# Decoder layer on one core: the order of a two-sided clamp on GpSimd, and context matmuls in pairs of key tiles

## The chip, the cores and the metric

One Trainium2 chip (trn2), one of its cores. The metric is the device time of one execution in microseconds (us). All work, eight batches of a decoder layer, is one launch.

## The reference, cut to what matters

A batch is 256 rows of width 256. Each goes through causal self-attention (16 heads of width 16), cross-attention over 1601 context rows of width 64 (16 heads), and a feed-forward layer whose activations are rounded and clamped to 8-bit range.

```python
x = x + attn(layernorm(x))                      # 16 heads, causal
# cross-attention, per head: q_r, k_r and kv_rope come from folded weights
scores = einsum('bhsr,bhlr->bhsl', q_r, k_r)    # s = 256 queries, l = 1601 keys
attn   = softmax(scores, axis=-1)
ctx_c  = einsum('bhsl,bld->bhsd', attn, kv_rope)
x = x + (project ctx_c)
# feed-forward
scale = maximum(max(abs(x), axis=-1), EPS) / 127.0
xq = clip(round(x / scale), -128.0, 127.0) * scale
h = sigmoid(xq @ Wg) * (xq @ Wu)
x = x + bitlinear(h, w_down)                    # clamps h in the same way
```

## The kernel before

The instruction streams of the engines are written out by hand and meet at semaphores. The main loop runs over 8 batches `b`, 4 query groups `q` (4 heads each, 1024 query columns in two halves of 512) and 13 key tiles `t` (128 keys, the last 65). I call (q, t) a step; a batch has 52 of them, numbered n = 13q + t.

In a step TensorE (PE) computes the scores of key tile t for both halves (lines 1378 and 1379, two matmuls each into `p_sc`). ScalarE (ACT) takes their exponential into `probs` (line 873) and signals `p_ready`. The next step's scores of a half wait for that signal, since `p_sc` has one bank per half. `probs` is a ring of 6 tiles. GpSimd (POOL) and VectorE (DVE) add the tiles up in `acc`.

Two more kinds of PE work are placed in the steps by tables:

- *Context matmuls* (`context`, line 1388): the values `kv` times `probs`, one pair per key tile, one matmul of the pair into output partitions 0 to 63 and one into 64 to 127 (64 columns of the array each). `PV_AT` says in which step which tiles' pairs are issued; (-1, 9) is tile 9 of the query group before. They sum up in one bank, `p_pv`, which ACT empties in step 2 (`pv_evac`). In step 2 PE also multiplies `acc` with ones (`total`, line 1397, again a pair of 64 columns each).
- *Chunks* (`chunk`, line 1361): 32 matmuls per query group of 402 keys that give the next group's score maxima, through a ring of 3 banks `p_mx` which DVE empties by a reduction each (line 1080). `CHUNK_PLAN` gives for each step how many come after the first half's scores, after the second half's, and after the context matmuls. Behind the last chunk DVE takes `nmax` and PE transposes it in step 11 (`max_rows`, line 1368).

Behind these the step issues *side work*: self-attention of the next batch (`a_side`) and feed-forward of the batch before (`d_side`), by step number. Of self-attention, `s0` to `s11` are score blocks (lines 1201 and 1202), all into one bank, so `s4` must wait for `e3`, ACT's exponentials of `s3` (line 737), which ACT issues behind the exponentials of the main loop. `t0` to `t11` are transposes (line 1210). Three score blocks stand in the very step in which ACT handles the block before: `s4` in (1,4), `s7` in (1,9), `s10` in (2,1). `s2` stands in (1,1), a step behind `e1`.

Of the feed-forward, POOL scales, rounds and clamps: `xq` (lines 657 and 660, in (1,3)), `h0` and `h1` (lines 665 and 667, in (3,4) and (3,7)). ACT turns the result into bf16 (line 832), and PE transposes it (`hT0`, `hT1`, line 1331) in (3,7) and (3,9), then multiplies (`dn0`, `dn1`, line 1339).

```python
M_BANKS = 3
SUM_AT = 2
S_AT = (10, 12, 14, 16, 17, 19, 21, 22, 24, 26, 27, 29)
T_LAG = 3
```

Of the kernel before, what the change touches and what calls it, by code (L numbers as in the profile page):

```python
# [26 lines left out]
ALU = mybir.AluOpType  # L27
# [14 lines left out]
NK = (L + P - 1) // P  # L42
# [8 lines left out]
MAGIC = 12582912.0  # L51
# [5 lines left out]
CH_AT = (0, 400, 800, L - CH)  # L57
RING = 6

PV_AT = {1: ((-1, 9), (-1, 10), (-1, 11), (-1, 12)), 4: ((0, 0), (0, 1), (0, 2)), 7: ((0, 3), (0, 4), (0, 5)), 10: ((0, 6), (0, 7), (0, 8))}  # L60
SUM_AT = 2

NPC = 32

CHUNK_PLAN = {1: (0, 0, 2), 2: (1, 1, 1), 3: (1, 1, 1), 4: (1, 1, 2), 5: (1, 1, 1), 6: (1, 1, 1), 7: (1, 1, 2), 8: (1, 1, 1), 9: (1, 1, 1), 10: (1, 1, 2)}
PIECES = {}
_c = 0
for _t, _places in CHUNK_PLAN.items():  # L70
    PIECES[_t] = []
# [138 lines left out]
def at(sem, b, n):  # L210

    return (b + LEAD) * PER[sem.name] + n


def decoder(nc, x, ctx_kv, wq, wk, wv, wo, Wq, w_kc_q, w_kc_kv, W_qr, W_kr, Wo, w_gate, w_up, w_down, cos_t, sin_t, out):
    with ExitStack() as ctx:  # L216
        def sb(name, shape, dt=F32):
            return ctx.enter_context(nc.sbuf_tensor(name, shape, dt))
# [4 lines left out]
        def sem(name, per=0):  # L223
            if per:
                PER[name] = per
                counted.append(made := ctx.enter_context(nc.semaphore(name)))
                return made
            return ctx.enter_context(nc.semaphore(name))
# [53 lines left out]
        xn3 = sb("xn3", [P, TT, DM])  # L282
# [26 lines left out]
        hb = [lent[:, i * FF:(i + 1) * FF] for i in range(TT)]  # L309
# [7 lines left out]
        f_set = [(probs[:, 0, :], probs[:, 1, 0:256], probs[:, 1, 256:832]),  # L317
                 (f_room[:, 0:1024], f_room[:, 1024:1280], f_room[:, 1280:1856])]
        f_wq = [[w[:, 256 * a:256 * a + 256] for a in range(2)] for w, _, _ in f_set]
        f_kcq = [[w[:, 512 + 192 * a:704 + 192 * a] for a in range(2)] for w, _, _ in f_set]  # L320
        f_kckv = [[(w[:, 896 + 64 * a:960 + 64 * a]) for a in range(2)] for w, _, _ in f_set]
        f_wqr = [[w[:, 128 * a:128 * a + 128].rearrange("p (t r) -> p t r", t=2) for a in range(2)] for _, w, _ in f_set]
        f_wo = [[w[:, 256 * a:256 * a + 256].rearrange("p (t k) -> p t k", t=2) for a in range(2)] for _, _, w in f_set]
# [50 lines left out]
        f_chain, f_mult, f_xq, f_th, f_hq, f_hs = sem("f_chain", 19), sem("f_mult", 4), sem("f_xq", 1), sem("f_th"), sem("f_hq", 2), sem("f_hs", 3)  # L374
# [28 lines left out]
        def batches(eng, one):  # L403

            for b in range(NB):
                one(b, b % 2)
# [122 lines left out]
        def _(pool):  # L529
# [27 lines left out]
            def rstd(b, k):  # L557

                pool.wait_ge(ln_aggr[k], at(ln_aggr[k], b, 1))
                pool.wait_ge(ln_rstd[k], at(ln_rstd[k], b, 0))  # L560
                pool.tensor_scalar_add(ln_ve[k][:, :], ln_mv[k][:, :, 1], LN_EPS).then_inc(ln_veps[k], 1)  # L561
                pool.wait_ge(ln_veps[k], at(ln_veps[k], b, 1))
                pool.wait_ge(ln_done[k], at(ln_done[k], b, 0))
                pool.tensor_tensor(ln_rs[k][:, :], ln_ve[k][:, :], negp[:, :], ALU.pow).then_inc(ln_rstd[k], 1)
                pool.wait_ge(ln_rstd[k], at(ln_rstd[k], b, 1))
                for tt in range(TT):
                    ins = pool.tensor_scalar(ln_nb[k][:, tt:tt + 1], ln_mv[k][:, tt, 0:1], ln_rs[k][:, tt:tt + 1], -1.0, ALU.mult, ALU.mult)
                ins.then_inc(ln_bias[k], 1)
# [82 lines left out]
            def d_side(b, bp, name):  # L651
                if name == "lnf":
                    rstd(b, "f")
                if name == "xq":
                    pool.wait_ge(f_chain, at(f_chain, b, 3))
                    for tt in range(TT):
                        pool.tensor_scalar(xn3[:, tt, :], xn3[:, tt, :], f_s[:, 8 * tt + 1:8 * tt + 2], MAGIC, ALU.mult, ALU.add).then_inc(f_mult, 1)  # L657
                    for tt in range(TT):
                        pool.wait_ge(f_mult, at(f_mult, b, 1 + tt))
                        ins = pool.tensor_scalar(xn3[:, tt, :], xn3[:, tt, :], MAGIC - 128.0, MAGIC + 127.0, ALU.max, ALU.min)  # L660
                    ins.then_inc(f_xq, 1)
                if name in ("h0", "h1"):
                    tt = int(name[1:])
                    pool.wait_ge(f_chain, at(f_chain, b, HS_LINK[tt] + 5))
                    pool.tensor_scalar(hb[tt], hb[tt], f_s[:, 8 * tt + 6:8 * tt + 7], MAGIC, ALU.mult, ALU.add).then_inc(f_mult, 1)  # L665
                    pool.wait_ge(f_mult, at(f_mult, b, 3 + tt))
                    pool.tensor_scalar(hb[tt], hb[tt], MAGIC - 128.0, MAGIC + 127.0, ALU.max, ALU.min).then_inc(f_hq, 1)  # L667

            def step(b, bp, q, t):
                nb, nq = (b, q + 1) if q < NQ - 1 else (b + 1, 0)  # L670
                if t == 1 and not (last(b) and q == NQ - 1):
                    q_copy_high(nb, nq)
                if t - 1 in POOL_ADDS:
                    add(b, q, t - 1)

                if (q, t) == (0, 7) and not first(b):
                    normalise(b - 1, NQ - 1)
                if t == 0 and q >= 2:
                    normalise(b, q - 2)
                if (q, t) == (0, 0) and not first(b):  # L680
                    normalise(b - 1, NQ - 2)
                n = q * NK + t
                for name in D_POOL.get(n, ()) if not first(b) else ():
                    d_side(b - 1, 1 - bp, name)
                for name in A_POOL.get(n, ()) if not last(b) else ():
                    a_side(b + 1, 1 - bp, name)
                if n in ROPE_AT and not last(b):
                    rope(b + 1, 1 - bp, ROPE_AT[n])
# [17 lines left out]
            for name in D_LAST_POOL:  # L706
                d_side(NB - 1, 1, name)
# [484 lines left out]
        def _(pe):  # L1192
# [161 lines left out]
            def chunk(b, bp, q, c):  # L1354
                r, k = divmod(c, 4)
                if c == 0:
                    pe.wait_ge(m_out[M_BANK["qp", b, q]], M_NTH["qp", b, q])
                    pe.wait_ge(side_out[A_BANK["k3"]], a_at(b, "k3"))
                if M_NTH["mx", b, q, c] > 1:
                    pe.wait_ge(m_out[M_BANK["mx", b, q, c]], M_NTH["mx", b, q, c] - 1)  # L1360
                pe.matmul(m_bank("mx", b, q, c)[:, 0:CH], Q1[q % 2][:, r * P:(r + 1) * P], K1[bp][:, CH_AT[k]:CH_AT[k] + CH],  # L1361
                          start=True, stop=True).then_inc(m_full[M_BANK["mx", b, q, c]], 1)
# [18 lines left out]
            def context(b, bp, q, t):  # L1381
                if t == 0:
                    pe.wait_ge(pv_out, at(pv_out, b, q))
                for s in range(2):
                    pe.wait_ge(p_ready[s], at(p_ready[s], b, q * NK + t + 1))
                m = tile_rows(t)
                for s in range(2):
                    ins = pe.matmul(p_pv[s * DC:(s + 1) * DC, :], kv[bp][0:m, t, 0:DC], probs[0:m, slot(b, q, t), s * QC:(s + 1) * QC],  # L1388
                                    start=t == 0, stop=t == NK - 1, skip_group_check=True)
                ins.then_inc(pv_done, 1)  # L1390
# [10 lines left out]
            def step(b, bp, q, t):  # L1401
# [7 lines left out]
                for s in range(2):  # L1409
                    score_half(b, bp, q, t, s)  # L1410
                    if has_next:
                        for c in pieces[s]:
                            chunk(nb, nbp, nq, c)
                for back, tile in PV_AT.get(t, ()):
                    if back == 0:
# [19 lines left out]
            for n, name in enumerate(("wq", "wk", "wv")):  # L1435
                if n >= 2:
                    pe.wait_ge(wt_out, n - 1)
                for kt in range(KT):
                    for t in range(2):
                        ins = pe.transpose(p_side[:, n % 2, kt * DM + t * P:kt * DM + (t + 1) * P],  # L1440
                                           small_w[name][:, t, kt * P:(kt + 1) * P], ident[:, :])
                ins.then_inc(wt_full, 1)
            for n in range(2):
                pe.wait_ge(wt_out, 2 + n)
                for gg in range(2):
                    g = 2 * n + gg
                    for t in range(2):
                        ins = pe.transpose(p_side[:, (3 + n) % 2, gg * DM + t * P:gg * DM + (t + 1) * P],
                                           small_wo[:, t, 4 * g:4 * g + 4, :].rearrange("p h d -> p (h d)"), ident[:, :])
# [88 lines left out]
                        step(b, bp, q, t)  # L1538

            batches(pe, batch)  # L1540
            for _, t in PV_AT[1]:
                context(NB - 1, 1, NQ - 1, t)
            total(NB - 1, NQ - 1)
            for name in D_LAST_PE:
# [34 lines left out]
```

## Time and profile before

| | us |
|---|---|
| median of 3 runs | 1722.52 (1722.33 to 1724.34) |
| the profiled execution | 1723.03 |
| its span, first to last instruction | 1721.3 |

The profile is of one execution, so sums are made against 1723.03 us, of which 1.7 us lie outside the span. The mean granted clock of TensorE was 0.973 of full speed. The profile's rows have a start time, a duration, an engine, a line of the kernel and a form; an idle time in square brackets names what ended it. Two things need care. A PE matmul's duration overlaps the next one's, so what a matmul costs is the distance from its start to the next start. And a row marked x12 holds twelve instructions; an fp32 context matmul shows as two, so a pair counts 4.

### The profile page before, as it was taken

How to read it: one execution, taken by the hardware profiler on the slowest of the kernel's cores; microseconds unless marked ns; L12 is line 12 of the kernel's file. 1: busy time of each engine (PE TensorE's matmuls, PEld its weight loads, DVE VectorE, ACT ScalarE, POOL GpSimd, SP SyncE). 2: the span in 40 equal slices, each digit the busy share in tenths (PEclk: the TensorE clock that was granted, in tenths of full speed). 3: DMA queues.
4: the chain of work that ended last, by engine and by line, in shares of the span. 5: the costliest groups of instructions: out<-in, count | busy, mean ns of one | idle time of the engine just before them, and what ended most of it. 6: DMA issues, size and time to landing. Idle time of an engine off the chain costs nothing. (4 is left out here: it accounts for less than half of the span.)

```text
span 1721.3 us, 23881 instructions
## 1 busy us (share of the span) xinstructions
PE 1592.8 (93%) x7916; PEld 989.3 (57%) x7930; DVE 954.1 (55%) x1847; ACT 884.9 (51%) x1994; POOL 1146.8 (67%) x1003
## 2 busy tenths in 40 slices
PE   5988999999999999999999999999999999999974
PEld 3555666666665666566655666566655666565532
DVE  5214465656566465656566565656566566656522
ACT  2551455555655455545555455545655465545532
POOL 2120696669757786769667787769667876766663
PEclk9896899999999999999999999999999999999996
DMA  7220000000000000000000000000000000000000
GB/s 175 87 59 1 0 8 23 8 7 1 7 23 13 7 8 23 7 14 7 1 23 13 7 7 22 7 14 7 1 23 13 7 7 7 8 13 8 7 19 6
DMA packets 59477, 30.15 MB, mean 18 GB/s; under 512 B 39644, under 2 KB 55004, under 8 KB 59356
## 3 DMA queue, kind: packets, MB, share of 16 engines
q1 hardware_dynamic: 59356, 28.63, 6.2%
q8 instruction: 65, 1.06, 0.2%
q14 instruction: 56, 0.46, 0.1%
HBM read 26.12 MB, written 2.23 MB: 16 GB/s over the span
## 5 line engine op out<-in xcount | busy, mean ns | idle before, releaser
L1080 DVE TENSOR_REDUCE pmax<-p_mx 128x1 f32<-128x402 f32 x1024 | 546.7, 570 | 396.1 <-PE p_mx L1361 380.9
L639 POOL TENSOR_TENSOR acc<-acc,probs 128x512 f32<-128x512 f32 x512 | 638.5, 1277 | 92.1 <-ACT probs L873 89.8
L873 ACT ACTIVATE probs<-p_sc 128x512 f32<-128x512 f32 (+1 forms) x832 | 470.3, 599 | 406.6 <-PE p_sc L1379 402.8
L1388 PE MATMUL p_pv<-probs,kv 128*64 128x512 f32 (+1 forms) x1664 | 386.4, 601 | 0.0
L1378 PE MATMUL p_sc<-Q,K 128*128 128x512 f32 (+1 forms) x832 | 369.7, 444 | 12.3 <-ACT probs L873 10.1
L1361 PE MATMUL p_mx<-K,Q 128*128 128x402 f32 x1024 | 331.2, 373 | 13.0 <-DVE pmax L1080 9.5
L1379 PE MATMUL p_sc<-Q,K 128*128 128x512 f32 (+1 forms) x832 | 329.8, 396 | 0.0
L1361 PEld LDWEIGHTS p_mx<-K,Q 128*128 128x128 f32 x1024 | 185.7, 191 | 184.7 <-issue 109.2
L1388 PEld LDWEIGHTS p_pv<-probs,kv 128*64 128x64 f32 (+1 forms) x1664 | 108.3, 137 | 207.7 <-issue 182.7
L608 POOL TENSOR_TENSOR ps<-ps,s_inv 128x512 f32<-128x512 f32 x96 | 119.6, 1246 | 148.0 <-DVE s_inv L989 147.6
L1378 PEld LDWEIGHTS p_sc<-Q,K 128*128 128x128 f32 (+1 forms) x832 | 154.3, 185 | 74.8 <-ACT probs L873 34.0
L1379 PEld LDWEIGHTS p_sc<-Q,K 128*128 128x128 f32 (+1 forms) x832 | 155.0, 186 | 8.5
L1100 DVE TENSOR_TENSOR acc<-acc,probs 128x1024 f32<-128x1024 f32 (+1 forms) x96 | 131.8, 1373 | 18.5 <-POOL acc L639 14.6
L1201 PE MATMUL p_side<-kTs,qm 128*128 128x256 f32 (+1 forms) x512 | 119.8, 349 | 19.0 <-ACT ps L737 17.3
L980 DVE TENSOR_REDUCE s_nm<-p_side 128x2 f32<-128x512 f32 (+1 forms) x96 | 66.4, 692 | 81.5 <-PE p_side L1202 80.9
L737 ACT ACTIVATE ps<-p_side,s_nm 128x128 f32<-128x128 f32 (+1 forms) x256 | 103.9, 417 | 4.7 <-DVE s_nm L980 4.5
L713 ACT ACTIVATE pT<-p_side 128x512 f32<-128x512 f32 (+1 forms) x104 | 62.0, 596 | 79.9 <-PE p_side L1210 79.2
L1201 PEld LDWEIGHTS p_side<-kTs,qm 128*128 128x128 f32 x512 | 79.6, 190 | 37.5 <-ACT ps L737 24.1
L614 POOL CAST Q<-Q 64x1024 fp32r<-64x1024 f32 x32 | 33.0, 1030 | 94.9 <-ACT Q L713 94.9
L636 POOL TENSOR_TENSOR acc<-probs 128x512 f32<-128x512 f32 x64 | 80.0, 1268 | 7.5 <-ACT probs L873 7.5
L1072 DVE TENSOR_TENSOR Q<-p_mx,Q 64x512 fp32r<-64x512 f32 x64 | 44.1, 690 | 57.0 <-ACT Q L713 56.5
L561 POOL TENSOR_SCALAR ln_vea<-ln_mva 128x2 f32<-128x2 f32 x8 | 1.8, 229 | 97.7 <-DVE ln_mva L964 97.7
(204 smaller groups left out, 1747.8 us busy)
## 6 DMA issues: line engine op xcount, KB each, us to landing
sums<-r_dram SPq DMA_DIRECT2D x64, 128.0 KB, 2.9
kv_in<-in_ctx_dram SPq DMA_DIRECT2D x8, 384.0 KB
x_in<-in_x_dram SPq DMA_DIRECT2D x8, 256.0 KB, 3.4
out_dram<-xn SPq DMA_DIRECT2D x8, 256.0 KB, 2.2
qm<-in_L_ffn_w_gate_dram SPq DMA_DIRECT2D x2, 512.0 KB, 4.6
probs<-in_L_xattn_Wq_dram SPq DMA_DIRECT2D x8, 128.0 KB, 2.3
probs<-in_L_xattn_Wo_dram SPq DMA_DIRECT2D x8, 128.0 KB, 2.4
ctxT<-in_L_xattn_Wq_dram SPq DMA_DIRECT2D x8, 128.0 KB, 2.2
```

What stands on the lines that cost most here:

```text
L608: pool.tensor_tensor(v, v, s_inv[:, n, 0:nh].unsqueeze(2).to_broadcast([P, nh, w]), ALU.mult).then_inc(s_norm, 1)
L636: pool.tensor_tensor(a[:, cs], probs[:, slot(b, q, 0), cs], probs[:, slot(b, q, 1), cs], ALU.add).then_inc(add_pool[s], 1)
L639: pool.tensor_tensor(a[:, cs], a[:, cs], probs[:, slot(b, q, t), cs], ALU.add).then_inc(add_pool[s], 1)
L737: ins = act.activation(ps[n % 2][:, j * w:(j + 1) * w], a_bank(f"s{n}")[:, j * w:(j + 1) * w], ACT.Exp, bias=s_nm[:, n, j:j + 1], accum_ou ...
L873: act.activation(probs[0:m, slot(b, q, t), s * QC:(s + 1) * QC], p_sc[0:m, s, :], ACT.Exp).then_inc(p_ready[s], 1)
L1080: dve.tensor_reduce(pmax[q % 2][:, c // 4, c % 4:c % 4 + 1], m_bank("mx", b, q, c)[:, 0:CH], AX.X, ALU.max).then_inc(m_out[M_BANK["mx", b, ...
L1100: dve.tensor_tensor(a[0:m, :], a[0:m, :], probs[0:m, slot(b, q, t), :], ALU.add).then_inc(add_dve, 1)
L1201: pe.matmul(o[:, j * w:(j + 1) * w], qm[:, h, qt * P:(qt + 1) * P], kTs[:, h // 8, 0:w], start=True, stop=False)
L1361: pe.matmul(m_bank("mx", b, q, c)[:, 0:CH], Q1[q % 2][:, r * P:(r + 1) * P], K1[bp][:, CH_AT[k]:CH_AT[k] + CH], start=True, stop=True).the ...
L1378: pe.matmul(p_sc[0:m, s, :], K1[bp][:, ks], Q1[q % 2][:, cs], start=True, stop=False)
L1379: pe.matmul(p_sc[0:m, s, :], K2[bp][:, ks], Q2[q % 2][:, cs], start=False, stop=True).then_inc(sc_full[s], 1)
L1388: ins = pe.matmul(p_pv[s * DC:(s + 1) * DC, :], kv[bp][0:m, t, 0:DC], probs[0:m, slot(b, q, t), s * QC:(s + 1) * QC], start=t == 0, stop=t ...
```

## The change

The clamp on POOL is written with the minimum as its first operation and the maximum as its second. The context pairs, before in four blocks per query group (4, 3, 3 and 3 tiles), stand in seven (2, 1, 2, 2, 2, 2 and 2), of which the single tile 12 stands in step 2 just ahead of `total`. The chunks are re-dealt so that steps 2, 3, 5, 7 and 9 have four, steps 4 and 8 three, and steps 1, 6 and 10 two. The last three context pairs of the program stand behind the loop, before four.

```diff
-PV_AT = {1: ((-1, 9), (-1, 10), (-1, 11), (-1, 12)), 4: ((0, 0), (0, 1), (0, 2)), 7: ((0, 3), (0, 4), (0, 5)), 10: ((0, 6), (0, 7), (0, 8))}
+PV_AT = {0: ((-1, 10), (-1, 11)), 2: ((-1, 12),), 3: ((0, 0), (0, 1)), 5: ((0, 2), (0, 3)), 7: ((0, 4), (0, 5)), 9: ((0, 6), (0, 7)), 11: ((0, 8), (0, 9))}
-CHUNK_PLAN = {1: (0, 0, 2), 2: (1, 1, 1), 3: (1, 1, 1), 4: (1, 1, 2), 5: (1, 1, 1), 6: (1, 1, 1), 7: (1, 1, 2), 8: (1, 1, 1), 9: (1, 1, 1), 10: (1, 1, 2)}
+CHUNK_PLAN = {1: (0, 0, 2), 2: (1, 1, 2), 3: (1, 1, 2), 4: (1, 1, 1), 5: (1, 1, 2), 6: (1, 1, 0), 7: (1, 1, 2), 8: (1, 1, 1), 9: (1, 1, 2), 10: (1, 1, 0)}
...
-                        ins = pool.tensor_scalar(xn3[:, tt, :], xn3[:, tt, :], MAGIC - 128.0, MAGIC + 127.0, ALU.max, ALU.min)
+                        ins = pool.tensor_scalar(xn3[:, tt, :], xn3[:, tt, :], MAGIC + 127.0, MAGIC - 128.0, ALU.min, ALU.max)
...
-                    pool.tensor_scalar(hb[tt], hb[tt], MAGIC - 128.0, MAGIC + 127.0, ALU.max, ALU.min).then_inc(f_hq, 1)
+                    pool.tensor_scalar(hb[tt], hb[tt], MAGIC + 127.0, MAGIC - 128.0, ALU.min, ALU.max).then_inc(f_hq, 1)
...
-            for _, t in PV_AT[1]:
+            for t in range(NK - 3, NK):
```

The order of POOL's, ACT's and the transfer queue's instructions is the same before and after; PE's and DVE's differ. First PE in step (1,4) of a middle batch, where the score block `s4` (lines 1201 and 1202) stands; before:

```order
L1379 MATMUL p_sc<-Q_1,K_1 128x512
L1361 MATMUL p_mx<-K_1,Q_0 128x402
L1388 MATMUL p_pv<-probs,kv 64x512 x6
L1361 MATMUL p_mx<-K_1,Q_0 128x402 x2
L1210 MATMUL p_side<-ident,ps 128x128 x4
L1201 MATMUL p_side<-kTs,qm 128x256
```

and now:

```order
L1378 MATMUL p_sc<-Q_1,K_1 128x512
L1379 MATMUL p_sc<-Q_1,K_1 128x512
L1361 MATMUL p_mx<-K_1,Q_0 128x402 x2
L1210 MATMUL p_side<-ident,ps 128x128 x4
L1201 MATMUL p_side<-kTs,qm 128x256
```

The three context pairs that stood between the scores and `s4` are gone from this step. Second, PE in step (1,9), where `s7` stands; before:

```order
L1379 MATMUL p_sc<-Q_1,K_1 128x512
L1361 MATMUL p_mx<-K_1,Q_0 128x402 x2
L1210 MATMUL p_side<-ident,ps 128x128 x4
L1201 MATMUL p_side<-kTs,qm 128x256
L1202 MATMUL p_side<-causal,identb 128x128
```

and now:

```order
L1361 MATMUL p_mx<-K_1,Q_0 128x402
L1388 MATMUL p_pv<-probs,kv 64x512 x4
L1361 MATMUL p_mx<-K_1,Q_0 128x402 x2
L1210 MATMUL p_side<-ident,ps 128x128 x4
L1201 MATMUL p_side<-kTs,qm 128x256
```

Two context pairs now stand ahead of `s7`, with one chunk more.

## Rows read from the trace of the kernel before

**Rows 1.** The page, busy time (share of the span) and instructions of each engine.

```profile
PE 1592.8 (93%) x7916; PEld 989.3 (57%) x7930; DVE 954.1 (55%) x1847; ACT 884.9 (51%) x1994; POOL 1146.8 (67%) x1003
```

**Rows 2.** Busy time by stretch, batches 1 to 6 (then clock, DMA share, GB/s).

```profile
353.30:1508.80 1155.50, 1112.21 (x5683) 701.85 (x5694) 694.28 (x1356) 633.43 (x1422) 859.42 (x738) 1.00 0.04 11
```

**Rows 3.** Waits of PE from 180 to 1610 us: total, times, longest.

```profile
PE p_side L1201 <- ACT ps L737: 14.7, 14, 1.3
PE p_sc L1378 <- ACT probs L873: 9.2, 30, 0.4
PE p_mx L1361 <- DVE pmax L1080: 9.2, 19, 0.8
PE p_side L1331 <- ACT pT L832: 8.2, 6, 1.4
PE p_mx L1368 <- DVE nmax L1088: 7.3, 16, 0.8
```

**Rows 4.** Timeline of PE, batch 3, step (1,4): a context block of three tiles.

```profile
805.43 2.79 PE L1388 MATMUL p_pv<-probs,kv 128*64 128x512 f32 x12
808.16 0.64 PE L1361 MATMUL p_mx<-K,Q 128*128 128x402 f32 x2
808.63 0.60 PE L1210 MATMUL p_side<-ident,ps 128*128 128x128 f32 x4
809.07 0.60 PE L1201 MATMUL p_side<-kTs,qm 128*128 128x256 f32 x2
```

**Rows 5.** Timeline of PE, batch 3, step (2,1): a context block of four tiles.

```profile
842.15 0.40 PE L1379 MATMUL p_sc<-Q,K 128*128 128x512 f32 x1
842.47 3.66 PE L1388 MATMUL p_pv<-probs,kv 128*64 128x512 f32 x16
846.06 0.64 PE L1361 MATMUL p_mx<-K,Q 128*128 128x402 f32 x2
```

**Rows 6.** Timeline of PE, the last context block and the last total.

```profile
1664.05 3.66 PE L1388 MATMUL p_pv<-probs,kv 128*64 128x512 f32 x16
1667.54 1.03 PE L1397 MATMUL p_mx<-acc,ones 128*64 128x512 f32 x4
```

**Rows 7.** Timeline of PE, batch 3, step (1,9), with the block s7.

```profile
824.34 0.39 PE L1379 MATMUL p_sc<-Q,K 128*128 128x512 f32 x1
824.57 0.54 PE L1361 MATMUL p_mx<-K,Q 128*128 128x402 f32 x2
824.95 0.60 PE L1210 MATMUL p_side<-ident,ps 128*128 128x128 f32 x4
826.82 0.70 PE L1201 MATMUL p_side<-kTs,qm 128*128 128x256 f32 x2 [1.26 <-ACT ps L737]
```

**Rows 8.** Timeline of ACT, batch 3, step (1,4): exponentials, last row of e3.

```profile
804.78 1.17 ACT L873 ACTIVATE probs<-p_sc 128x512 f32<-128x512 f32 x2 [1.59 <-PE p_sc L1379]
...
807.12 0.22 ACT L737 ACTIVATION_READ_ACCUMULATOR ps<-p_side,s_nm 128x1 f32 x1
```

**Rows 9.** POOL's scale-and-round and clamp, by line: durations ns min/median/max.

```profile
L667 POOL TENSOR_SCALAR qm<-qm x16: 3620/3624/3641, 518.2 to 1709.2; 128x1024 f32<-128x1024 f32 x16
...
L660 POOL TENSOR_SCALAR xn<-xn x16: 1060/1068/1078, 418.1 to 1693.5; 128x256 f32<-128x256 f32 x16
...
L665 POOL TENSOR_SCALAR qm<-qm,f_s x16: 1118/1119/1121, 517.0 to 1708.0; 128x1024 f32<-128x1024 f32 x16
...
L657 POOL TENSOR_SCALAR xn<-xn,f_s x16: 468/475/485, 417.1 to 1691.8; 128x256 f32<-128x256 f32 x16
```

**Rows 10.** Timeline of PE, last batch, step (3,9), the transposes hT1.

```profile
1654.61 1.01 PE L1331 MATMUL p_side<-identb,pT 128*128 128x128 bf16 x8 [5.54 <-ACT pT L832]
```

**Rows 11.** Timeline of PE, the end: hT0, dn0, hT1.

```profile
1709.16 1.01 PE L1331 MATMUL p_side<-identb,pT 128*128 128x128 bf16 x8 [4.90 <-ACT pT L832]
...
1711.38 1.86 PE L1339 MATMUL p_side<-wdT,qm 128*128 128x256 bf16 x8 [1.21 <-ACT qm L713]
...
1714.08 1.01 PE L1331 MATMUL p_side<-identb,pT 128*128 128x128 bf16 x8 [0.84 <-ACT pT L832]
```

## The prediction

> **What bounds the kernel now.** I read the page's busy shares first: PE is busy for 93% of the span, the next engine, POOL, for 67% [rows 1]. Cut to batches 1 to 6, PE is busy for 1112.21 of 1155.50 us at a granted clock of 1.00 [rows 2]. So PE's own stream sets the time there: what the change adds between two PE starts is paid, and it can give back only where PE waits. Then I read PE's waits, which are few: 48.6 us in the five rows from 180 to 1610 us [rows 3]. At the end it is different: in the last batch PE waits 5.54 us at once for a clamped tile [rows 10], and in the last feed-forward POOL's clamp is a link of a serial chain [rows 11]. Durations come from the profiled execution of 1723.03 us, 0.5 us above the median, which I leave out of account.
>
> **Part 1, more context blocks.** A block of three tiles takes 2.73 us from its start to the next (805.43 to 808.16), one of four 3.59 us (842.47 to 846.06) [rows 4, 5]. A tile thus costs 0.86 us and each block 0.15 us besides. The block starts 0.32 us after a score matmul (842.15 to 842.47), where a chunk in the same place starts 0.23 us after it (824.34 to 824.57) [rows 5, 7]: 0.09 us. Two chunks behind a block take 0.47 us (808.16 to 808.63), and without one 0.38 us (824.57 to 824.95) [rows 4, 7]: 0.09 us again. A block costs 0.33 us, or 0.24 us where no chunk stands behind it. Where context meets `total` nothing is lost: four pairs took 3.49 us up to it [rows 6]. So tile 12 and `total` in step 2 count as one block. Blocks per query group: before 4 and `total`, 5; now 7. The two more, less the missing chunks behind those in steps 0 and 11, cost 2 x 0.33 less about 0.06, so 0.6 us. Over 31 query groups: **+18.6 us** (from 2 x 0.24 x 31 = 15 to 2 x 0.33 x 31 = 20.5). The Trainium skill, page TensorEngine Tiling (Array Packing), section Key Properties, states that a change of tiling mode, not just of tile, drains TensorE; the rows agree, with 0.15 us and 0.09 us on either side of a 64-column block and none between context and `total`. The page speaks against this change.
>
> **Part 2, PE's waits.** A flagged wait is smaller than its price: `s7` starts 1.87 us after `t5` (824.95 to 826.82), where `s4` starts 0.44 us after its transposes [rows 4, 7]. That is 1.43 us for 1.26 flagged. I go by such distances. I take each row of waits in turn, for the 6.5 batches in which both kinds of side work or most of it run.
>
> - *`nmax`* (7.3 us) [rows 3]. The last chunk moves ahead of all of step 10's side work, and two pairs (1.72 us) come between scores and transpose in step 11. Gone: **-8**.
> - *The three score blocks behind ACT* (14.7 us) [rows 3]. In (1,9) two pairs now cover 1.43 us: -1.43. In (1,4) three pairs leave. There the exponentials start at 804.78 and `e3` ends at 807.34 [rows 8], 2.6 us later; PE with scores, chunks and transposes alone would be at `s4` about 1.2 us after those exponentials start. So `s4` waits: +1.35. In (2,1) four pairs leave ahead of `s10`, with one chunk fewer as cover than in (1,4): +1.65. `s2` in (1,1) loses its cover of four pairs, but `e1` was issued a step earlier: +0.35. Together +1.9 a batch, **+13** (1.92 x 6.5) (down to +5 if ACT reaches its side work sooner, up to +18).
> - *Scores behind the exponentials* (9.2 us, 30 times) [rows 3]. Steps without context and side work run at ACT's pace. Pairs now stand in steps 0, 5 and 11, which had these waits; steps 6 and 10 have one or two chunks fewer and wait a little instead: **-8**.
> - *Chunks behind DVE* (9.2 us) [rows 3]. Ten chunks between two context blocks become six or seven: **-8**.
> - *`hT1`* (8.2 us, six times, up to 1.4) [rows 3]. It waits for `h1`'s clamp. Tiles 6 and 7 now stand ahead of it in (3,9). But two tiles that used to stand between step 3 and here went to other steps; I put the gain at -6, and at **-9** if the clamp is short (part 3).
>
> The sum is -20 us with a short clamp, -17 us with the long one.
>
> **Part 3, the clamp.** `h`'s clamp takes 3.624 us for 1024 elements a partition, scale-and-round of the same tile 1.119 us; for 256 elements it is 1.068 against 0.475 [rows 9]. Per element that is (3624 - 1068)/768 = 3.33 ns against 0.84 ns, with nearly the same fixed part. Data, type and instruction are the same kind, so the price hangs on the pair of operations. No row shows minimum first. The bounds are 1.12 us (the cheap pair) and 3.62 us (unchanged). I take 1.12, as the rows show that two operations with constants can run at 0.84 ns, and the slow rate needs a reason in that pair which another order may not have; it is a choice, hardly better than even. It saves 2.5 us per `h` tile and 0.6 us per `xq` tile.
>
> In the steady batches POOL is not the bound, and what it hides is in `hT1` above. In the last batch's last query group, without chunks, PE waits 5.54 us for `h1` [rows 10]. POOL's two `h` clamps and the additions between them are one queue; two short clamps take 5.0 us out of it, of which the additions lose an estimated 1.1 again, as they then wait for their exponentials: `h1` is ready 3.9 us sooner. Tiles 6 and 7 now stand ahead of the wait, where they cost nothing, so two tiles fewer follow it: 1.7 us, and an estimated 1 us for what those pairs took beyond 0.86 each behind so long a pause. PE reaches the last `total` 3.9 + 2.7 = 6.6 us earlier: **-6.6** (long clamp: -2.7, by the moved tiles alone). In the final feed-forward the two `xq` clamps shorten the chain by 2 x 0.6 = 1.2 us. `hT0` starts 2.5 us earlier; `dn0` takes 1.9 us from 1711.38 [rows 11], so ends at 1710.8 on the old scale and frees PE for `hT1`, which stood at 1714.08: 3.3 us. Together **-4.5**.
>
> The hidden edits: DVE's work is the same and only dealt anew, behind PE's 93%; the query-shift transfer starts behind the same transpose as before and has the same PE work ahead of its use, so it moves with it. The ring of 6 `probs` tiles needs tile t - 6 done: the tightest case was tile 9 for step 2, issued in step 1; it is now two steps or more. The emptying of `p_pv` in step 2 must be over for tile 0 in step 3, not 4: ACT needs about 0.6 us for it, and PE has `total`, two chunks and the scores of step 3 ahead, over 2.5 us. If that cover failed, each query group would pay up to 1 us.
>
> **The sum.** 1723.0 + 18.6 - 20 - 6.6 - 4.5 = **1710.5 us**, 0.7% faster. About 0.2% (3.4 us) is what a measurement of this kernel tells from no change.
>
> **The rivals.**
>
> - *The clamp stays at 3.6 us.* Then 1723.0 + 18.6 - 17 - 2.7 = 1722 us: no change. For it: both orders are two comparisons with constants, and nothing in the rows separates them. Chance 0.22.
> - *Waits move and do not go* (slower). Its place is the three score blocks behind ACT. If `s4`, `s10` and `s2` wait at the upper bound (+18 us), and the chunks and scores return 6 us where I count 16, the steady part is +18.6 + 18 - 8 - 6 - 6 = +17 us. With a long clamp that gives 1737 us, with a short one 1725 to 1730. It decides once the waits returned in the steady part fall under 7.5 us with a short clamp (18.6 less the 11.1 us of the end), under 16 us with a long one. For it: PE has only 4% idle time to give back [rows 2], and the added block cost is sure. Chance 0.20.
> - *Larger gain.* With short clamps and `s4` and `s10` at the lower bound (+5 us in place of +13), 1702 us. For it: POOL and ACT are far from full [rows 1], and more even work lets them run ahead. Chance 0.13.
>
> My forecast has 0.45. **How the numbers follow.** Its own range is 1705 to 1717, from the bounds of part 1 and part 2. The whole range goes from 1700, below the larger gain, to 1729, which takes in the unchanged clamp and the milder half of the slower case; some 0.2 lies outside. Faster: 0.45 + 0.13, and a little of the unchanged clamp, 0.59; same: most of that case, 0.19; slower: 0.22.
>
> **What would show it.** The clamp's row: 1.1 or 3.6 us. Starts around a block of two tiles: 1.87 us to the next start. New waits of PE for ACT at `s4` and `s10`, none at `s7`, none for `nmax`. A batch, 192.6 us before (1155.5/6) [rows 2], at about 192.0 us (4 x 0.6 more, 20/6.5 less). The end: PE's wait before the last `hT1` gone in the last batch, the chain behind `total` 4.5 us shorter. I am wrong if the clamp is unchanged, or if new waits exceed the old.

## The result, and the profile after

The changed kernel takes 1699.36 us (median of 4 runs, 1698.63 to 1700.48) against 1722.5 us before: a ratio of 0.9864, 95% interval 0.9847 to 0.9881. It is 1.4% faster, seven times what can be told from no change. The forecast was 1710.5 us, in a range from 1700 to 1729. The time lies 0.6 us below that range, so the prediction was wrong in size. The sign was right.

The profiled execution took 1699.2 us with a span of 1697.5 us, against 1723.03 and 1721.3 before. The page, then batches 1 to 6 (first scores of batch 1 to first scores of batch 7):

```profile
PE 1601.3 (94%) x7915; PEld 978.5 (58%) x7930; DVE 962.2 (57%) x1847; ACT 888.2 (52%) x1994; POOL 1099.1 (65%) x1003
```

```profile
351.90:1499.00 1147.10, 1120.76 (x5683) 695.75 (x5694) 701.98 (x1357) 635.80 (x1422) 822.93 (x738) 1.00 0.04 11
```

Beside [rows 1, 2] PE is busy for 8.5 us more and POOL for 47.7 us less. A batch takes 191.2 us (1147.1/6) for 192.6. I forecast about 192.0. PE's waits from 180 to 1610 us (total, times, longest):

```profile
PE p_side L1201 <- ACT ps L737: 25.2, 27, 1.4
PE p_mx L1361 <- ACT sums L713: 2.4, 6, 0.4
PE p_sc L1378 <- ACT probs L873: 1.5, 6, 0.3
```

Beside [rows 3] the waits for `nmax` (L1368) and for the clamped tile (L1331) are gone. So are nearly all waits of the scores for their exponentials, and the chunks no longer wait for DVE. The score blocks wait for ACT twice as often: 25.2 us where it was 14.7. Here is one of the new waits, `s4` in step (1,4) of batch 3:

```profile
802.47 0.60 PE L1210 MATMUL p_side<-ident,ps 128*128 128x128 f32 x4
804.36 0.70 PE L1201 MATMUL p_side<-kTs,qm 128*128 128x256 f32 x2 [1.28 <-ACT ps L737]
```

From the transposes to `s4` it is 1.89 us (802.47 to 804.36); [rows 4] had 0.44 us. But the step as a whole shrank from 6.13 to 4.55 us, since three context pairs left it. A block of two pairs, one step further on:

```profile
806.94 1.94 PE L1388 MATMUL p_pv<-probs,kv 128*64 128x512 f32 x8
808.81 0.63 PE L1361 MATMUL p_mx<-K,Q 128*128 128x402 f32 x2
```

It takes 1.87 us to the next start, as forecast. Now the clamp on POOL (shortest/median/longest ns; 1024 elements, then 256):

```profile
L667 POOL TENSOR_SCALAR qm<-qm x16: 1041/1042/1045, 518.8 to 1687.9; 128x1024 f32<-128x1024 f32 x16
L660 POOL TENSOR_SCALAR xn<-xn x16: 401/401/402, 416.5 to 1673.9; 128x256 f32<-128x256 f32 x16
```

It was 3624 and 1068 ns in [rows 9]. With the minimum first it is a little cheaper even than the scale-and-round that stood beside it. The wait of [rows 10] in the last batch is gone: the transposes of `hT1` (L1331) start 1.87 us after the pairs ahead of them, which is the pairs' own distance.

```profile
1636.06 1.94 PE L1388 MATMUL p_pv<-probs,kv 128*64 128x512 f32 x8
1637.93 0.62 PE L1331 MATMUL p_side<-identb,pT 128*128 128x128 bf16 x8
```

And the end, which answers to [rows 11]:

```profile
1686.36 1.01 PE L1331 MATMUL p_side<-identb,pT 128*128 128x128 bf16 x8 [2.32 <-ACT pT L832]
1688.57 1.86 PE L1339 MATMUL p_side<-wdT,qm 128*128 128x256 bf16 x8 [1.21 <-ACT qm L713]
1690.23 1.06 PE L1331 MATMUL p_side<-identb,pT 128*128 128x128 bf16 x8
```

PE waited 4.90 us ahead of the first of these; it is 2.32 now. The last `hT1` follows straight behind `dn0`.

Where the 23.8 us of the two spans went is best read from starts on PE. The table compares the two kernels with the first two experiments, which take the change apart. The last query group is counted up to the first scores of its last step, (3,12).

| stretch, us | before | changed | clamp alone (e1) | tables alone (e2) |
|---|---|---|---|---|
| up to the first scores of batch 1 | 353.3 | 351.9 | 352.4 | 352.5 |
| batches 1 to 6 | 1155.5 | 1147.1 | 1146.2 | 1161.7 |
| last batch, first three query groups | 113.2 | 111.7 | 112.1 | 111.6 |
| last query group, to (3,12) | 40.9 | 33.3 | 33.3 | 38.8 |
| behind that | 58.3 | 53.5 | 53.5 | 56.5 |

### The profile page after: what moved, and what is told of

Read it like the earlier page. It is cut to its first block and busy times, and to the rows that moved or that the text cites. A ratio compares the mean times of both kernels' runs of the same rounds, so it can differ in the third digit from the quotient of the medians.

```text
span 1697.5 us, 23880 instructions
## 1 busy us (share of the span) xinstructions
PE 1601.3 (94%) x7915; PEld 978.5 (58%) x7930; DVE 962.2 (57%) x1847; ACT 888.2 (52%) x1994; POOL 1099.1 (65%) x1003
## 5 line engine op out<-in xcount | busy, mean ns | idle before, releaser
L1388 PE MATMUL p_pv<-probs,kv 128*64 128x512 f32 (+1 forms) x1664 | 406.2, 606 | 0.0
L1361 PEld LDWEIGHTS p_mx<-K,Q 128*128 128x128 f32 x1024 | 182.1, 190 | 173.3 <-issue 117.3
L1388 PEld LDWEIGHTS p_pv<-probs,kv 128*64 128x64 f32 (+1 forms) x1664 | 99.5, 136 | 182.9 <-issue 131.0
L1100 DVE TENSOR_TENSOR acc<-acc,probs 128x1024 f32<-128x1024 f32 (+1 forms) x96 | 136.9, 1426 | 27.9 <-ACT probs L873 14.2
```

Of the source, the lines that this page charges most:

```text
L1100: dve.tensor_tensor(a[0:m, :], a[0:m, :], probs[0:m, slot(b, q, t), :], ALU.add).then_inc(add_dve, 1)
```

## The experiments

### e1 and e2: each half of the change alone

The theory on record was that the tables cost about as much as they give and the short clamp gains at the end. The rival was that the gain lies in the tables' waits. e1 takes the clamp alone:

```diff
-pool.tensor_scalar(..., MAGIC - 128.0, MAGIC + 127.0, ALU.max, ALU.min)
+pool.tensor_scalar(..., MAGIC + 127.0, MAGIC - 128.0, ALU.min, ALU.max)
```

> The kernel before with the clamp's minimum first, tables unchanged. Theory A (the clamp saves at the end and in the waits for hT1): hT1's waits go, 8.2 us flagged and some 8.5 us real in batches 1 to 6, the last query group loses 3.9 us of its 5.54 us wait, the final chain 4.5 to 4.8 us: about 1723 - 17 = 1706 us. Theory B (only the final chain is bound by the clamp, and the additions queued on POOL keep h1 late elsewhere): 1723 - 5 = 1718 us. PE's waits at the chunks, for nmax and for the score block s7 stay as before in both.

e2 takes the two tables alone and keeps the old clamp:

```diff
-PV_AT = {1: ((-1, 9), (-1, 10), (-1, 11), (-1, 12)), 4: ..., 7: ..., 10: ...}
+PV_AT = {0: ((-1, 10), (-1, 11)), 2: ((-1, 12),), 3: ..., 5: ..., 7: ..., 9: ..., 11: ...}
-CHUNK_PLAN = {..., 2: (1, 1, 1), 3: (1, 1, 1), 4: (1, 1, 2), 5: (1, 1, 1), 6: (1, 1, 1), ...}
+CHUNK_PLAN = {..., 2: (1, 1, 2), 3: (1, 1, 2), 4: (1, 1, 1), 5: (1, 1, 2), 6: (1, 1, 0), ...}
```

> The changed tables with the old clamp, maximum first. Theory A of the prediction: added blocks 18.6 us, waits returned 17 us and 2.7 us in the last query group, so about 1722 us. Theory C (blocks cost less than 0.3 us each or more waits return than counted, which would be the 9 us by which the steady part was missed): about 1710 to 1713 us. The waits for hT1 show whether they go with the tables alone: under 0.5 us each if tiles 6 and 7 cover them, over 1 us if POOL's queue follows.

Measured: e1 1699.76 us, ratio 0.9878 (0.9848 to 0.9908). e2 1724.77 us, ratio 1.0022 (1.0006 to 1.0038). **The clamp alone gives the whole gain**, 21.5 us. Both theories for e1 (1706 and 1718 us) asked too little of it; e2 came 2.8 us above the 1722 us of its theory A. The tables alone lose 3.6 us with the long clamp, and with the short one they give nothing that can be told: e1 and the changed kernel have overlapping intervals. PE's waits of e1 from 180 to 1610 us:

```profile
PE p_side L1201 <- ACT ps L737: 14.7, 14, 1.3
PE p_mx L1361 <- DVE pmax L1080: 9.2, 19, 0.8
PE p_sc L1378 <- ACT probs L873: 9.1, 30, 0.4
PE p_mx L1368 <- DVE nmax L1088: 7.7, 17, 0.8
```

Of [rows 3], one row alone is gone: L1331, the wait for the clamped tile. Step (3,9) of batch 3, where it stood, shrank from 3.50 to 2.00 us, and batches 1 to 6 by 9.3 us. In the last query group only a trace of the 5.54 us of [rows 10] is left:

```profile
1637.88 0.61 PE L1331 MATMUL p_side<-identb,pT 128*128 128x128 bf16 x8 [0.16 <-ACT pT L832]
```

That group shrank by 7.6 us, more than the wait. From the last score matmul to these transposes it was 5.92 us before (1648.69 to 1654.61) and is 0.55 us here: 5.4 us. The other 2.2 us are slower matmuls behind the long wait. Before, TensorE's granted clock fell to 0.50, the lower of its two levels (1.2 GHz), while PE waited, and came back some 5 us after the wait. The second row is the stretch, with the clock as the third number from its end:

```profile
1657.36 3.83 PE L1388 MATMUL p_pv<-probs,kv 128*64 128x512 f32 x12
1652.70:1659.50 6.80, 4.89 (x18) 2.71 (x20) 0.00 (x0) 4.25 (x6) 6.72 (x6) 0.50 0.00 0
```

The eight transposes took 1.01 us there and 0.61 us in e1, and the block of three pairs 3.76 us to the next start against 2.72 us. In e1 the clock stood at 1.00 through the group.

In e2 the same wait grew from 8.2 us to:

```profile
PE p_side L1331 <- ACT pT L832: 10.4, 6, 1.8
```

In batch 3 of e2 it stands behind the two pairs that were to cover it, and the chunks that follow them:

```profile
919.36 1.94 PE L1388 MATMUL p_pv<-probs,kv 128*64 128x512 f32 x8
921.23 0.64 PE L1361 MATMUL p_mx<-K,Q 128*128 128x402 f32 x2
923.57 0.61 PE L1331 MATMUL p_side<-identb,pT 128*128 128x128 bf16 x8 [1.70 <-ACT pT L832]
```

The cover failed because POOL's queue moved with it. In batch 3 of both kernels POOL works without a pause from the scaling of `h0` to the end of `h1`'s clamp, for 17.3 us before and 17.4 us in e2. Counted from the first scores of (3,3), PE was through with its work ahead of the wait 1.2 us later than before (22.9 for 21.7 us), but the clamp ended 1.5 us later (23.4 for 21.9 us). That is the second reading on record for e2, "over 1 us if POOL's queue follows". Why `h0`'s scaling starts 1.45 us later in e2, I did not follow.

Two of e2's six waits, of 1.74 and 1.76 us, were followed by a stretch at the lower clock, the first of them from 1310.60 us:

```profile
1310.60:1314.00 3.40, 3.40 (x15) 2.84 (x12) 0.84 (x2) 2.82 (x5) 3.40 (x3) 0.50 0.00 0
```

In those two batches steps (3,9) to (3,12) took 15.4 us for 14.4 to 14.5 us in the other four, so the clock cost 1.0 us each time. The kernel before (waits up to 1.4 us there), e1 and the changed kernel had a clock of 1.00 all through batches 1 to 6.

### e3 and e4: each table alone

Both have the short clamp. e3 is the changed kernel with the old chunks:

```diff
-CHUNK_PLAN = {..., 3: (1, 1, 2), 4: (1, 1, 1), 5: (1, 1, 2), 6: (1, 1, 0), ..., 9: (1, 1, 2), 10: (1, 1, 0)}
+CHUNK_PLAN = {..., 3: (1, 1, 1), 4: (1, 1, 2), 5: (1, 1, 1), 6: (1, 1, 1), ..., 9: (1, 1, 1), 10: (1, 1, 2)}
```

> The changed kernel with the old chunk table; context pairs and clamp as changed. If the new deal of chunks matters, the waits of chunks for the vector engine (9.2 us flagged before, none after) and for nmax come back in part: 1701 to 1706 us. If the pairs alone removed them: within 1 us of the changed kernel, 1699 us.

e4 is e1 with the new chunks, so the context pairs stand in the old blocks:

```diff
 PV_AT = {1: ((-1, 9), (-1, 10), (-1, 11), (-1, 12)), 4: ..., 7: ..., 10: ...}
-CHUNK_PLAN = {..., 3: (1, 1, 1), 4: (1, 1, 2), 5: (1, 1, 1), 6: (1, 1, 1), ..., 10: (1, 1, 2)}
+CHUNK_PLAN = {..., 3: (1, 1, 2), 4: (1, 1, 1), 5: (1, 1, 2), 6: (1, 1, 0), ..., 10: (1, 1, 0)}
```

> The kernel before with short clamp and new chunk table, context blocks as before (4, 3, 3, 3 tiles). Against the clamp alone it shows what the chunk table does by itself: with one chunk fewer in steps 6 and 10, nmax is ready earlier (7.3 us of waits go), but four chunks in steps 2, 3, 5 and 9 press on the vector engine where no context block hides it. Theory A: 2 to 6 us faster than the clamp alone, mostly nmax. Rival: new waits of chunks take it all, within 1 us of the clamp alone.

Measured: e3 1710.73 us (0.9938, 0.9913 to 0.9964), e4 1708.47 us (0.9933, 0.9909 to 0.9956). Each table alone loses some 9 to 11 us against both e1 and the changed kernel, and is slower than any expectation on record had it (1701 to 1706 us or 1699 us for e3; for e4 a gain, or within 1 us of e1). PE's waits of e3, then of e4 (both 180 to 1590 us):

```profile
PE p_side L1201 <- ACT ps L737: 22.7, 24, 1.4
PE p_mx L1361 <- DVE pmax L1080: 14.3, 26, 0.8
```

```profile
PE p_mx L1361 <- DVE pmax L1080: 18.4, 26, 0.9
PE p_side L1201 <- ACT ps L737: 12.8, 14, 1.0
```

In e4 the wait for `nmax` is gone from the view: the earlier last chunk alone does that. But chunks without pairs between them run into DVE, 18.4 us for 9.2. In e3 neither the scores nor `nmax` appear, so the new places of the pairs do that alone; again the chunks run into DVE. A chunk table is fitted to the pairs around it.

### e5 and e6: what a block costs

e5 is the changed kernel again, as a base on the same chip. e6 splits one block of two pairs into two of one, so it adds one block per query group and no work:

```diff
-7: ((0, 4), (0, 5)), 9: ...
+7: ((0, 4),), 8: ((0, 5),), 9: ...
```

> The changed kernel once more, on the chip of the next three, as their base. 1699 us, within 0.2%.

> The changed kernel with the pair of tiles 4 and 5 split: tile 4 stays in step 7, tile 5 goes to step 8. One block more per query group, 31 in all, nothing else moved. Theory A (a block costs 0.24 to 0.33 us, as the distances between starts say): +8 to +10 us, 1707 to 1709 us. Theory C (a block costs much less, which would explain that the tables cost nothing net): under +4 us. If waits of step 8 hide part of it, the distances in query groups without waits there still show 0.33 us.

Measured: e5 1696.13 us (0.986, 0.9846 to 0.9875), e6 1709.68 us (0.9939, 0.9924 to 0.9954). One more block per query group costs 13.5 us over 31 groups, 0.44 us each, where I had expected 8 to 10 us. Steps (1,7) and (1,8) of e6 in batch 3, from first scores to first scores of (1,9):

```profile
818.30 0.48 PE L1378 MATMUL p_sc<-Q,K 128*128 128x512 f32 x1
...
819.77 1.08 PE L1388 MATMUL p_pv<-probs,kv 128*64 128x512 f32 x4
820.78 0.64 PE L1361 MATMUL p_mx<-K,Q 128*128 128x402 f32 x2
...
821.61 0.48 PE L1378 MATMUL p_sc<-Q,K 128*128 128x512 f32 x1
...
823.07 1.08 PE L1388 MATMUL p_pv<-probs,kv 128*64 128x512 f32 x4
824.08 0.45 PE L1361 MATMUL p_mx<-K,Q 128*128 128x402 f32 x1
...
825.61 0.49 PE L1378 MATMUL p_sc<-Q,K 128*128 128x512 f32 x1
```

A block of one pair takes 1.01 us, 0.86 + 0.15. The two steps take 3.31 + 4.00 = 7.31 us; in e5 they took 4.18 + 2.80 = 6.98 us. That is 0.34 us for the block, and over batches 1 to 6 the same steps give 0.34 us in groups 0 and 1 and 0.34 to 0.37 us in group 2. The prediction had 0.33. In group 3 the two steps are 0.61 to 0.66 us longer. There the second chunk behind the block of (3,7) waits for DVE's reduction, too briefly for a flag: the two chunks take 0.74 us to the next start (914.65 to 915.39), where they take 0.47 us in e5. The mean of the four groups is 0.42 us, or 13 of the 13.5 us. The Trainium skill, page TensorEngine Tiling (Array Packing), section Key Properties, states that a change of tiling mode drains TensorE; the trace agrees that each pair of changes costs time, 0.34 us here.

### e7, e8 and e10: the pairs where PE waits anyway

If blocks cost what they do and waits are what they give back, fewer blocks put right where PE waits should win. e7 has six blocks per query group, the one with `total` among them, for seven in the changed kernel:

```diff
-PV_AT = {0: ((-1, 10), (-1, 11)), 2: ((-1, 12),), 3: ..., 5: ..., 7: ..., 9: ..., 11: ...}
+PV_AT = {1: ((-1, 10), (-1, 11)), 2: ((-1, 12),), 4: ((0, 0), (0, 1)), 6: ((0, 2), (0, 3)), 9: ((0, 4), (0, 5), (0, 6)), 12: ((0, 7), (0, 8), (0, 9))}
-CHUNK_PLAN = {..., 3: (1, 1, 2), 4: (1, 1, 1), 5: (1, 1, 2), 6: (1, 1, 0), 7: (1, 1, 2), ...}
+CHUNK_PLAN = {..., 3: (1, 1, 1), 4: (1, 1, 2), 5: (1, 1, 1), 6: (1, 1, 2), 7: (1, 1, 1), ...}
```

> The changed kernel with the context blocks put where the score blocks s4, s7, s10 and s1 wait for the scalar engine: tiles 10 and 11 of the group before in step 1, 12 in step 2, 0 and 1 in step 4, 2 and 3 in step 6, 4 to 6 in step 9, 7 to 9 in step 12; six blocks in place of seven, chunks re-dealt to 2, 4, 3, 4, 3, 4, 3, 3, 4, 2. If the new waits of the changed kernel at s4 and s10 (about 1.5 us each per batch) are what eats the gain of the tables: they go, with one block less per group (1.3 us per batch), and 2 to 3 us per batch come back as waits for the exponentials in steps without context: 1685 to 1692 us. Rival: the waits only move, 1697 us or more.

e8 leaves the old blocks alone and only ends the chunks earlier, with the short clamp:

```diff
-CHUNK_PLAN = {1: (0, 0, 2), ..., 9: (1, 1, 1), 10: (1, 1, 2)}
+CHUNK_PLAN = {1: (0, 0, 3), ..., 9: (1, 1, 2), 10: (1, 1, 0)}
```

> Short clamp and the old context blocks, with a milder re-dealing of the chunks: three in step 1 behind the block of four, four in step 9, two in step 10 ahead of its block, the others as before. It should take the waits for nmax (7.3 us flagged) without the waits for the vector engine that four chunks in steps 2, 3 and 5 brought (18.4 us flagged with the full new table and old blocks). If so about 1692 us against 1700 for the clamp alone; if nmax goes and chunk waits in step 9 and 10 take its place, within 2 us of 1700.

e10 is e7 with the old, long clamp in both places:

```diff
-pool.tensor_scalar(..., MAGIC + 127.0, MAGIC - 128.0, ALU.min, ALU.max)
+pool.tensor_scalar(..., MAGIC - 128.0, MAGIC + 127.0, ALU.max, ALU.min)
```

> The placement of the context blocks under the waits, with the maximum first. If the clamp is worth the same with any table, 22 to 28 us more than the 1682 us with the short clamp: 1704 to 1710 us. If this table covers hT1's wait as well (tiles 4 to 6 stand ahead of it in step 9), only the last query group and the final chain pay, 8 to 12 us: 1690 to 1694 us.

Measured: **e7 1681.72 us** (0.9774, 0.976 to 0.9789), faster than both kernels: 14.4 us under e5 and under its expected 1685 to 1692 us. e8 1699.22 us (0.9877, 0.986 to 0.9893), the same as e1. e10 1698.18 us (0.9865, 0.9847 to 0.9883). Waits of PE in e7, from 180 to 1580 us:

```profile
PE p_sc L1378 <- ACT probs L873: 10.8, 36, 0.4
PE p_mx L1368 <- DVE nmax L1088: 2.8, 8, 0.7
PE p_mx L1361 <- DVE pmax L1080: 1.9, 6, 0.3
```

No score block waits for ACT any more: 25.2 us of the changed kernel are gone, for 9.3 us more of waits ahead of the scores. A batch takes 188.7 us. The block that is gone is one without a chunk behind it, for 0.24 us (7 us in 31 groups). With 12 us less of waits, counted by distances as below, that would make 19 us, and 14.4 were measured; where the rest went I did not follow. In e8 the same view from 180 to 1590 us:

```profile
PE p_mx L1361 <- DVE pmax L1080: 17.9, 27, 1.0
```

The wait for `nmax` went, and as much came back in the chunks ahead of it: step (2,11) of batch 3 fell from 2.00 to 1.50 us, step (2,9) rose from 2.15 to 3.48 us. I had expected 1692 us; e8's rival, that the wait only moves, was right.

The three pairs of kernels with long and short clamp give the clamp's worth on three tables: 21.5 us on the old (e1), 25 to 28 us on the changed (1724.77 less 1699.36, or by the ratios 1.0022 less 0.986), 16.5 us on e7's (1698.18 against 1681.72; 15.7 by the ratios). It is no constant, and e10's time lies between the two expectations on record, 1690 to 1694 and 1704 to 1710 us. It hangs on how much of the clamp PE's order hides. In e10 the wait in the steady batches is half of that of before, 4.5 us:

```profile
PE p_side L1331 <- ACT pT L832: 4.5, 6, 0.8
```

and in the last batch it stands nearly whole:

```profile
1631.47 1.01 PE L1331 MATMUL p_side<-identb,pT 128*128 128x128 bf16 x8 [4.91 <-ACT pT L832]
```

### e9 and e11: which operations are slow on GpSimd

Is two comparisons with the maximum first the slow form, or are comparisons slow in general and minimum first an exception? e9 takes the two `xq` tiles through one comparison each, and `h0` and `h1` through one order each:

```diff
+xq, tile 0: tensor_scalar(..., MAGIC - 128.0, None, ALU.max)
+xq, tile 1: tensor_scalar(..., MAGIC + 127.0, None, ALU.min)
+h0: tensor_scalar(..., MAGIC - 128.0, MAGIC + 127.0, ALU.max, ALU.min)
+h1: tensor_scalar(..., MAGIC + 127.0, MAGIC - 128.0, ALU.min, ALU.max)
```

> The changed kernel with four forms of the clamp side by side, to price them. Of the two xq tiles (256 elements) the first is clamped by a maximum alone and the second by a minimum alone (the other bound is left out). h0 (1024 elements) has the maximum first, h1 the minimum first. Theory A (the pair in that order is the slow thing): both single operations at 0.40 us or under, h0's at 3.62 and h1's at 1.04 us. Theory B (a maximum as first operation is slow by itself): the lone maximum at 1.07 us and the lone minimum at 0.40 us. The mean of one line would lie between, so the durations are read one by one.

e11 pairs each comparison with a multiplication by 1, and swaps `h0` and `h1`:

```diff
+xq, tile 0: tensor_scalar(..., MAGIC - 128.0, 1.0, ALU.max, ALU.mult)
+xq, tile 1: tensor_scalar(..., 1.0, MAGIC + 127.0, ALU.mult, ALU.min)
```

> The changed kernel with xq's first tile under the pair maximum, multiply by 1 and its second under the pair multiply by 1, minimum (the other bound is left out in each), and h0 with the minimum first, h1 with the maximum first. Theory A (only the pair maximum, minimum is slow): both pairs at 0.40 to 0.48 us. Theory B (a maximum first is slow whatever follows): the first at 1.07 us. Theory C (most pairs are slow, and a few are short): both at 1.07 us. h1 at 3.62 us and h0 at 1.04 us in all.

Measured, one run each: 1705.33 and 1702.0 us. The rows of e9, then of e11 (shortest/median/longest ns):

```profile
L661 POOL TENSOR_SCALAR xn<-xn x8: 857/857/860, 417.5 to 1676.1; 128x256 f32<-128x256 f32 x8
L663 POOL TENSOR_SCALAR xn<-xn x8: 857/857/858, 418.4 to 1677.1; 128x256 f32<-128x256 f32 x8
L671 POOL TENSOR_SCALAR qm<-qm x8: 3631/3635/3637, 519.9 to 1687.6; 128x1024 f32<-128x1024 f32 x8
L673 POOL TENSOR_SCALAR qm<-qm x8: 1039/1040/1041, 532.4 to 1692.5; 128x1024 f32<-128x1024 f32 x8
```

```profile
L661 POOL TENSOR_SCALAR xn<-xn x8: 1081/1084/1086, 414.2 to 1672.6; 128x256 f32<-128x256 f32 x8
L663 POOL TENSOR_SCALAR xn<-xn x8: 1076/1077/1078, 415.4 to 1673.7; 128x256 f32<-128x256 f32 x8
```

A single comparison (0.857 us) takes twice as long as the pair minimum, maximum (0.401 us), where both theories had the lone minimum at 0.40. The two pairs of a comparison with a multiplication take as long as maximum, minimum does, as the last theory for e11 had it. So the short time belongs to a few pairs: of the seven forms timed, to minimum then maximum and to multiply then add. In e11 `h0` with the minimum first took 1.042 us and `h1` with the maximum first 3.637 us, the reverse of e9, so it is not `h0`'s or `h1`'s place that matters.

## Why the prediction was wrong, step by step

- **The clamp** (part 3). Right: taken 1.12 us, measured 1.042. I had called it hardly better than even. The argument, that an arithmetic pair at 0.84 ns per element shows what the engine can do, pointed the right way; its wording, that the slow rate needs a reason in that pair, was wrong. By e9 and e11 the long time is the common case.
- **Block costs** (part 1, +18.6 us). Right for a block with a chunk behind it, which is what e6 adds: 0.34 to 0.37 us in three of four groups, against 0.33. The sum is a little too large: of the seven blocks those in steps 0 and 11 have no chunk behind them, and by the rows' own price of 0.09 us that takes off 0.18 us per group, not 0.06. Two blocks then cost 0.48 us, 15 us in all, the lower bound given there.
- **The score blocks behind ACT** (+13 us). Right: `s4` (by 1.5 us), `s10` (1.5) and `s2` (0.3) wait, `s7` no longer does. The row grew from 14.7 in 14 waits to 25.2 in 27.
- **The last query group** (-6.6 us) and **the final chain** (-4.5 us). Nearly right together: -12.4 us for -11.1. The forecast counted to the last `total`, which comes 8.1 us sooner after the group's first scores than before. In e1, without any moved tile, it comes 6.7 us sooner. So my split (3.9 by the clamp, 2.7 by tiles) was wrong: the clamp gives 6.7 us, with the slower clock behind the long wait in it, and the tiles 1.4 us. At the end of the program e1 and the changed kernel are even again. But e5, the same kernel as the changed one, is 1.7 us shorter from step (3,12) on, and 1.4 us of that is one run of twenty matmuls (L1302), 6.18 us for 7.62. There the clock stood at 0.50 for the first 3.3 us of the run in e5 and for the first 6.2 us in the changed kernel's profile. So the end of a single profile does not tell 1.4 us.
- **The waits given back** (part 2): **here it failed**, in the terms `nmax` -8, scores -8 and chunks -8. I wrote that a flagged wait is smaller than its price and then went by flagged totals in these three rows. The trace of before shows what they leave out, for a score matmul and for a chunk:

```profile
739.24 0.39 PE L1379 MATMUL p_sc<-Q,K 128*128 128x512 f32 x1
739.93 0.50 PE L1378 MATMUL p_sc<-Q,K 128*128 128x512 f32 x1 [0.31 <-ACT probs L873]
```

```profile
716.99 0.40 PE L1379 MATMUL p_sc<-Q,K 128*128 128x512 f32 x1
718.17 0.46 PE L1361 MATMUL p_mx<-K,Q 128*128 128x402 f32 x1 [0.78 <-DVE pmax L1080]
```

Without a wait the next start follows after 0.23 us. Here it follows after 0.69 and 1.18 us, so the waits cost 0.46 and 0.95 us for 0.31 and 0.78 flagged. The flag starts at the end of the modelled duration of 0.39 us, and loses 0.15 to 0.17 us each time. For 30 short waits that is half as much again. (A score or chunk matmul that has waited also takes 0.1 us more to the next start, 0.34 for 0.23 behind 739.93; over batches 1 to 6 this is 5.0 us both before and after, and the table leaves it out.) With 0.165 us added per wait, before and after:

| row | forecast | by distances |
|---|---|---|
| `nmax`: 7.3 in 16, none | -8 | -9.9 |
| scores: 9.2 in 30, 1.5 in 6 | -8 | -11.7 |
| chunks: 9.2 in 19 (DVE), 2.4 in 6 (ACT) | -8 | -8.9 |
| score blocks: 14.7 in 14, 25.2 in 27 | +13 | +12.6 |
| sum | -11 | -17.9 |

That cancels the 15 to 18.6 us of the blocks. It agrees with e1 against the changed kernel: the tables are worth nothing. In batches 1 to 6 alone the same count, `hT1` included, gives -22.2 us, and the stretch shrank by 8.4 us. So all else, the blocks with it, cost 13.8 us, 0.58 us per query group, where the prediction had 0.6. `hT1` gives the rest: -9.2 us (8.2 and six times 0.165), for -9 forecast. Its other value, -6 with a long clamp, was wrong in sign, as e2 showed.

So for the steady part I forecast -1.4 us. The first scores of the last query group came 11.4 us earlier. The waits explain 7 of these 10 us. The rest lies in the start (1.4 us; e5, the changed kernel again, differs there by 0.7 us) and in the last batch's first three groups (1.6 us, of which e2 has 1.6 and e1 1.1). I did not find its cause.

**The rivals.** The unchanged clamp would have given 1722 us, and e2, which has it, took 1724.77 us: that rival's price was nearly right, but the clamp was short. The slower case named the right place, and its wait came at +12.6 us, not at its bound of +18; chunks and scores gave back 20.6 us (11.7 and 8.9), not 6. The larger gain is nearest in time, 1702 us, but that is luck: its condition was +5 us at the score blocks, which did not come. The range ended at 1700 because only that case reached so far down, and the totals of [rows 3] went into it as they stood.

## What to carry to other kernels

Price a wait by the distance from start to start, less the same distance where nothing waits, and multiply by the number of waits; flagged totals are too small, the more so the shorter the waits are. Judge an edit that has two halves by each half alone: here a reordering of two operations gave everything, and the moved matmuls paid for their own waits with their own blocks. Moved to the places where PE waited (e7), they gave 14 us more. A long wait costs more than itself where the clock falls behind it: 2.2 us beside 5.4 us here. And a clamp on GpSimd is worth writing both ways round and timing, before any work is moved to cover it.

## What the runs showed of the hardware

GpSimd's `tensor_scalar` on fp32 (128 partitions) has prices that hang on the pair and the order of operations, all with constants or a per-row scalar. The rows of max, min and of mult, add are in [rows 9], all others above:

| operations | 256 elements, us | 1024 elements, us |
|---|---|---|
| min, max | 0.401 | 1.042 |
| mult, add | 0.475 | 1.119 |
| max alone; min alone | 0.857 | |
| mult, min | 1.077 | |
| max, mult | 1.084 | |
| max, min | 1.068 | 3.624 to 3.637 |

Minimum first runs at (1042 - 401)/768 = 0.83 ns per element, maximum first at 3.33. A lone comparison costs more than minimum then maximum, and less than maximum then minimum. Why, no run here shows.

TensorE's granted clock was 1.00 in batches 1 to 6 of the two kernels. In the last batch it was 0.50 behind waits of 5.54 us (before), 3.91 us (e2) and 4.91 us (e10), and behind two of e2's six waits of 1.70 to 1.76 us.
